# Two moves of the probability transposes in an attention and mixture-of-experts kernel: the fourth behind output projection and turn of rows, the first two behind the third head's scores

**Profile.** How to read it: one execution, slowest core, us unless ns; L and a number is a source line. 1 busy time by engine, 2 the same in 40 slices (tenths; PEclk the granted TensorE clock), 3 DMA queues, 4 the chain that set the end, 5 groups by cost and what they waited for, 6 DMA issues and landing times.

```text
span 1044.8 us, 19588 instructions
## 1 busy us (share of the span) xinstructions
PE 1004.9 (96%) x6990; PEld 924.7 (89%) x6990; DVE 750.9 (72%) x2115; ACT 662.8 (63%) x1415; POOL 400.0 (38%) x484
## 2 busy tenths in 40 slices
PE   6899999999999999999999999999999999999995
PEld 5788878888879898888898799999999999999985
DVE  5787867787776787677877754438745788778895
ACT  5887667777766776677776743225334666666683
POOL 4555453445464445453555500000370222322232
PEclk9999999999999999999999999999999999999998
DMA  9500000000000000000000216565673232232221
GB/s 294 142 1 16 2 16 16 16 2 16 16 1 16 16 17 1 16 1 16 17 11 11 97 41 217 212 220 210 205 248 78 50 53 42 41 61 42 36 46 21
DMA packets 51376, 67.44 MB, mean 65 GB/s; under 512 B 9168, under 2 KB 47056, under 8 KB 50128
## 3 DMA queue, kind: packets, MB, share of 16 engines
q1 hardware_dynamic: 44128, 56.74, 17.0%
q0 software_dynamic: 7152, 9.46, 5.6%
HBM read 42.79 MB, written 23.40 MB: 63 GB/s over the span
## 4 chain that ended last, share of the span: by engine, by line
PE 71%; issue 10%; DVE 8%; POOL 5%; ACT 5%; DMA 1%; SPq 0%; POOLq 0%; DVEq 0%; ACTq 0%
PE scores L1478 6%; PE scores L1479 5%; PE scores L1480 5%; PE shared L1478 5%; PE shared L1480 5%; PE shared L1479 5%; PE flip L1565 5%; PE summed L1478 4%; PE summed L1479 4%; PE summed L1480 4%; PE mixed L1478 4%; PE mixed L1479 3%; PE mixed L1480 3%; PE flip L1478 3%; PE flip L1480 3%
## 5 line engine op out<-in xcount | busy, mean ns | idle before, releaser
L544 POOL TENSOR_TENSOR probs<-probs,rinv 128x256 f32<-128x256 f32 (+3 forms) x252 | 178.3, 738 | 174.0 <-DVE rinv L1012 174.0
L988 DVE CUSTOM_DVE_ANT_0 probs<-scores,mask 128x256 f32<-128x256 f32 (+3 forms) x252 | 118.9, 488 | 72.1 <-issue 72.1
L677 ACT ACTIVATE probs<-probs,nbias,rq 128x256 f32<-128x256 f32 (+3 forms) x252 | 163.9, 652 | 0.2 <-DVE nbias L1005 0.2
L612 POOL DMA_INDIRECT out<-y,meta x39 | 66.0, 1693 | 187.8 <-DVE y L1304 180.5
L521 POOL TENSOR_TENSOR rq<-ssq,power 128x4 f32<-128x4 f32 x80 | 82.4, 1030 | 94.0 <-DVE ssq L997 94.0
L906 DVE TENSOR_TENSOR pT_lo<-flip,pT_hi 128x512 fp32r<-128x512 f32 x160 | 103.7, 681 | 20.0 <-ACT pT_hi L683 19.9
L906 DVE TENSOR_TENSOR ew_lo<-resident,ew_hi 128x1024 fp32r<-128x1024 f32 (+3 forms) x114 | 112.8, 992 | 1.3 <-ACT ew_hi L691 1.0
L683 ACT ACTIVATE pT_hi<-flip 128x512 fp32r<-128x512 f32 x160 | 88.5, 595 | 22.3 <-PE flip L1565 21.9
L691 ACT ACTIVATE ew_hi<-resident 128x1024 fp32r (+6 forms) x114 | 97.7, 872 | 4.7 <-PE shared L1480 2.6
L1478 PE MATMUL scores<-kT_hi,qT_lo 128*128 128x128 f32 (+3 forms) x256 | 88.0, 344 | 8.0 <-DVE rowmax L988 7.2
L691 ACT ACTIVATE h_hi<-h 128x512 fp32r<-128x512 f32 (+1 forms) x96 | 53.6, 559 | 62.0 <-DVE h L1039 62.0
(11 more groups left out here) (248 smaller groups left out, 3311.1 us busy)
## 6 DMA issues: line engine op xcount, KB each, us to landing
resident<-experts SPq DMA_DIRECT2D x9, 1920.0 KB, 8.2
slots_dram<-rows_out SPq DMA_DIRECT2D x2, 2120.0 KB, 19.5
xb<-x2n_dram SPq DMA_DIRECT2D x16, 256.0 KB
out<-y SPq DMA_DIRECT2D x16, 256.0 KB
xb<-slots_dram SPq DMA_DIRECT2D x16, 256.0 KB
x_tok<-x SPq DMA_DIRECT2D x16, 128.0 KB, 2.2
probs<-Wq SPq DMA_DIRECT2D x8, 256.0 KB, 5.6
x_dram<-rows_out SPq DMA_DIRECT2D x16, 128.0 KB, 1.7
```

The lines of the kernel that those rows point to most:

```text
L544: pool.tensor_tensor(row, row, scale, ALU.mult).then_inc(s_probs, 1)
L612: pool.indirect_dma_start(out=out, out_offset=bass.IndirectOffsetOnAxis(ap=meta[:, r, EXPERTS:META].bitcast(mybir.dt.int32), axis=0), in_= ...
L677: nc.scalar.activation(row, row, ACT.Exp, bias=nbias[:, u, h:h + 1], scale=rq[:, s % KV, h:h + 1], accum_out=rowsum[:, u, h:h + 1]).then_i ...
L988: nc.vector.tensor_tensor_reduce(out=probs_of(s, h), in0=scores[p % 2][:, 0:n_keys], in1=mask[:, SEQ - n_keys:SEQ], scale=1.0, scalar=-3.0 ...
```

**Timings so far.**

- time, median of 3 runs: 1046.44 us (1046.4 to 1049.65)
- profiled execution, own time: 1046.63 us
- its span: 1044.8 us
- PE (TensorE matmul): 1004.9 us busy, 96%
- DVE (VectorE): 750.9 us, 72%
- ACT (ScalarE): 662.8 us, 63%
- POOL (GpSimd): 400.0 us, 38%
- mean granted TensorE clock: 0.995 of full speed

**Reference program.**

```python
x = x + attn(layernorm(x), Wq, Wk, Wv, Wo, gq, gk)
x = x + ffn(layernorm(x), w_router, wg, wu, wd, sg, su, sd)

# attn: 16 query heads, 4 key/value heads, head size 128
q = rms_norm((x @ Wq).reshape(B, S, 16, 128), gq)
k = rms_norm((x @ Wk).reshape(B, S, 4, 128), gk)
v = (x @ Wv).reshape(B, S, 4, 128)
a = softmax(causal(einsum('bqhd,bkhd->bhqk', q, repeat(k, 4)) * 128 ** -0.5))
return einsum('bhqk,bkhd->bqhd', a, repeat(v, 4)).reshape(B, S, 2048) @ Wo

# ffn: 8 experts of inner size 640, the best 2 per token by sigmoid scores,
# weighted by their share; 2 more experts that all tokens pass
```

**Modification.** Only TensorE's order of work in the loop over attention steps changes. The scores of head 2 come before flips 0 and 1, those of head 3 stay behind them. Flip 2 comes behind the fills of `middle` also in the steps with `g == KV - 1`. Flip 3 comes behind output projection and `late` (the turn of the next tile's rows), right before the mixes. The steps with `wraps` (last head of a sequence's last tile) keep their four scores ahead of all flips. The work behind the loop is as it was.

```diff
--- before.py
+++ after.py
@@ -1652,25 +1652,28 @@
                     scores_of(s, 3)
                 for f in early(s):
                     fill(f)
+                if not wraps:
+                    scores_of(s, 2)
                 for j in range(min(keys, 2)):
                     flip_tile(m, j)
                 if not wraps:
-                    scores_of(s, 2)
                     scores_of(s, 3)
                 if g < KV - 1:
                     for f in middle(s):
                         fill(f)
                 elif t:
                     project_out(t - 1, g)
-                for j in range(2, keys):
-                    flip_tile(m, j)
                 if g == KV - 1:
                     for f in middle(s):
                         fill(f)
-                elif t:
+                for j in range(2, min(keys, 3)):
+                    flip_tile(m, j)
+                if g < KV - 1 and t:
                     project_out(t - 1, g)
                 for f in late(s):
                     fill(f)
+                for j in range(3, keys):
+                    flip_tile(m, j)
                 for j in range(keys):
                     mix(m, j)
             s, z = ALL_STEPS - 2, ALL_STEPS - 1
```

**After the run.** The kernel now needs 0.55% less time.

| | before | changed |
|---|---|---|
| time, median of 5 runs | 1047.29 us (1046.4 to 1049.65) | 1041.51 us (1041.47 to 1041.95) |
| ratio | | 0.9945, 95% interval 0.9934 to 0.9957 |
| profiled execution, own time | 1046.63 us | 1041.47 us |
| its span | 1044.8 us | 1039.7 us |

What follows compares the result with a forecast made beforehand. TensorE was taken to bound the attention stretch (busy 146.05 of 150 us), so only its waits could change. 1046.4 - 2.3 - 1.5 - 1.5 + 1.6 + 0.5 = 1043.2 us, range 1039.5 to 1047.5 us.

Steps and rivals of the forecast that it cites:

- The wait of the mixes: Last-head-group steps with four keys: mixes stop waiting for low parts once the query projection precedes flips 3 and 4; 2.3 us gained.
- The wait of the fourth flip for its bank: Some six waits of the fourth flip for its bank, 0.50 us in one step, covered by output projection; 1.5 us gained.
- The wait for GpSimd's rows: First flip, now behind one more head's scores, waits less for GpSimd's scaled rows; at most 0.7 us each, 1.5 us together.
- The new wait on row maxima: Third head's scores need the first row maximum sooner; 0.1 us more in some 16 steps, 1.6 us lost.
- The late fourth flip on ScalarE: Evicting the fourth flip fits within three mixes (2.1 us) but holds back ScalarE's second exponential; 0.5 us lost.
- the way to the other side, 1050 us: Late fourth flip pushes ScalarE's work into the next step, 0.4 us in 16 steps, gains gone; slower by over 0.3%: 0.11.

**Why the prediction was right, and which of its terms were mis-sized.**

The prediction was 1043.2 us in a range of 1039.5 to 1047.5 us, and the kernel took 1041.51 us. Direction, main mechanism and the first place among the terms were right, and the size was short: it forecast a gain of 3.2 us from its start of 1046.4 us, and 5.8 us were measured. The time came out nearer than that by luck, as its start lay 0.9 us below the later median of the kernel before (1047.29 us).

**Main cause.** A flip is the transpose of the probabilities of one block of keys, numbered from 0; ScalarE copies its high part and VectorE subtracts to get the low part. A mix is the product of both with the values, and a step with two, three or four keys is one whose flips and mixes have that many blocks of keys. In the steps of a tile's last key/value head TensorE made flips 2 and 3 first and the query projection behind them, while ScalarE's fixed order copies the projection first. ScalarE stood for the projection with finished flips beside it, and the mix that needs the flips' low parts came to wait. With the projection moved ahead of these flips alone, the kernel took 1043.06 us, ratio 0.9951 (0.9934 to 0.9967), and its seven steps of that kind, four with three keys and three with four, shortened by 5.2 us; with that part alone undone in the changed kernel it took 1046.41 us, ratio 0.9986 (0.9976 to 0.9995). With ScalarE's order turned round instead, and TensorE's kept, it took 1040.72 us, ratio 0.993 (0.9914 to 0.9947), and the same seven steps shortened by 5.8 us. Either engine's order can be changed to meet the other's; what costs the time is that they differ.

The Trainium skill, "PSUM — Partial Sum Buffer", section "Engine vs sequencer instructions", says that ScalarE's queue is strictly first in, first out. The traces agree: ScalarE stood 2.46 us for the projection while two flips came to be done, and took them right behind it.

**The wait of the mixes, counted as 2.3 us.** The prediction said that the mixes waited for low parts which ScalarE's order made late, in four places of the weight-load queue (0.95, 0.97, 0.35 and 0.96 us), and that these waits go. The mechanism was right; the term was mis-sized, because places were missed. That queue held seven waits of 0.95 to 0.97 us in the last head's steps, 6.7 us in all, and the prediction had three of them. Its 0.35 us lay in a three-key step of the third head, and there the wait is still 0.33 us in the changed kernel. The prediction spoke of four-key steps alone, though four of the seven have three keys. In the matmul stream there were 4.4 us in 8 waits, of which 3.7 us went. The seven steps, cut out whole, won 5.3 us, 1.13 us each with four keys and 0.47 us each with three; less the bank's share, told next, that is an estimated 4.4 us for this term. A wait cost its step more than the idle time that the profile gives: with ScalarE's order turned, three-key steps lost a wait of 0.54 us and became 0.82 us shorter.

**The wait of the fourth flip for its bank, counted as 1.5 us.** The prediction said that the fourth flip waited for its PSUM bank, 0.50 us in one step, and that the output projection now takes this up. The 0.50 us is the third flip's wait, which stays (0.53 us in the changed kernel). The fourth flip's is the one behind it in the weight-load queue:

```profile
162.19 0.42 PEld L1565 LDWEIGHTS flip<-ident,probs 128*128 128x128 f32 x4 [0.18 <-DVE pT_lo L906]
```

The late fourth flip has an effect of its own in the first head's steps with four keys, 0.14 us each, 0.42 us in all. So for the part that the prediction named, the term was more than three times too large. More comes in the four-key steps of the last head, where both flips waited for the bank (0.22 and 0.18 us) and the query projection takes that up: there the changed kernel won 1.13 us a step, and the one with only ScalarE's order turned, in which these bank waits stay, 0.85 us. By this difference the bank gave some 0.85 us in the three steps, and 1.3 us with the 0.42 us, both estimates. The sum of the term came out about right, by luck.

**The wait for GpSimd's rows, counted as 1.5 us.** The first flip waited for rows that GpSimd scales, and the prediction gave back part of that, as one head's scores now stand ahead of it. The wait shrank by 2.1 us, but by the steps nothing was gained. The timeline of the kernel before, matmul stream, in a two-key step of the last head:

```profile
363.69 1.09 PE L1565 MATMUL flip<-ident,probs 128*128 128x128 f32 x8 [0.88 <-POOL probs L544]
```

and of the changed kernel, in the same step and in the one behind it (first the matmul stream, then the weight-load queue):

```profile
360.11 1.09 PE L1565 MATMUL flip<-ident,probs 128*128 128x128 f32 x8 [0.53 <-POOL probs L544]
...
367.30 0.19 PEld L1478 LDWEIGHTS scores<-kT_hi,qT_lo 128*128 128x128 f32 x1 [0.29 <-DVE rowmax L988]
```

The flips wait 0.35 us less, because one head's scores now stand ahead of them. In the next step these scores come to wait 0.29 us for the first row maximum, which VectorE makes late. Over the kernel -1.45 us in the last head's four steps with two keys stand against +1.55 us in the four behind. With the scores moved alone, the kernel took 1046.71 us, ratio 0.9991 (0.9982 to 1.0001).

**The new wait on row maxima, counted as 1.6 us.** The prediction expected 0.1 us more in each of some 16 steps, as the third head's scores need the first maximum sooner. The waits of the matmul stream on row maxima grew by 0.5 us (4.4 to 4.9 us), and the cost in length, 1.55 us, sits in the four steps that follow the last head's two-key ones. Taken together, this and the term before came to nothing both in the prediction (-1.5 + 1.6 us) and on the chip (-1.45 + 1.55 us).

**The late fourth flip on ScalarE, counted as 0.5 us, and the way to the other side, 1050 us.** The prediction feared that the late flip pushes ScalarE's work into the next step. Neither came: no step with a late fourth flip, other than the first head's that won, changed by more than 0.09 us. (The 1050 us did not follow from their own terms either: 0.4 us in each of 16 steps is 6.4 us, which gives 1052.8 us with the gains gone and 1049.6 us with them kept.) What decides it is ScalarE's wait for the mix at the start of a step, the room in which its late work can end. Before, between 40 and 600 us:

```profile
ACT oT_hi L688 <- PE mixed L1480: 53.6, 48, 2.8
```

and in the changed kernel:

```profile
ACT oT_hi L688 <- PE mixed L1480: 41.7, 49, 1.8
```

12 us of room were used up. A late fourth flip stands in ten steps, and behind each of them ScalarE still waits, but in some only just. The smallest such wait, at the same place before and in the changed kernel (timeline, ScalarE):

```profile
177.72 0.60 ACT L688 ACTIVATE oT_hi<-mixed 128x512 fp32r<-128x512 f32 x1 [1.53 <-PE mixed L1480]
...
176.01 0.60 ACT L688 ACTIVATE oT_hi<-mixed 128x512 fp32r<-128x512 f32 x1 [0.16 <-PE mixed L1480]
```

Of 1.53 us of room 0.16 us are left. The late flip cost nothing here; with how much more work a cost would begin was not tried.

**What stays open.** The change without its main part kept 1.4 us by medians where its steps show 0.14 us less in all, or 0.58 us without the first two steps, and with the scores moved alone it was 1.15 us by medians against 0.49 us. The runs of the kernel before spread over 3.5 us in that series, and no run separates this; whether moving the scores helps beyond what the steps show stays open. In the changed kernel the part behind attention took 0.65 us longer; in the other two kernels that won in attention it was 1.0 us (projection moved alone) and 0.6 us (ScalarE's order turned), and in the two that did not it was 0.2 and -0.1 us. Most of it is one wait of TensorE, 182 us behind the last attention step's scores, for rows of the experts' input that a DMA loads. In the changed kernel:

```profile
760.12 0.66 PE L1589 MATMUL shared<-ident,xb 128*128 128x128 f32 x4 [0.25 <-DMA xb<-x2n_dram]
```

In the two others that won it is 0.72 and 0.28 us, and in the kernel before and the two that did not win it isn't there. Counted from the last attention step's scores, this turn of rows begins 0.46, 0.89 and 0.44 us later in the three than in the kernel before. Why the load lands later in them was not tried.

**What to carry to other kernels.**

Where one engine makes several results and another takes them in a fixed order, lay the two programs side by side and look for a pair that stands in opposite orders: the sign in a profile is a consumer that waits for one result while a finished one lies beside it (2.46 us for the projection, two flips ready), and a third engine that waits behind it. Either side can be turned, as both were here.

Size such a change by whole steps, from the first instruction of one to that of the next, and over all steps of the kind, not by a few single waits: here three of seven equal waits were counted, and a step that became 0.36 us shorter made the one behind 0.33 us longer. An engine that still waits at the end of each step has room for later work, as much as its smallest such wait.

**What the runs showed of the hardware.**

With the projection moved alone, one step of the profiled execution (the second tile's last head) was 1.53 us longer, though the change does not touch it. The windows view of that kernel (length, busy us of each engine, then the granted clock of TensorE):

```profile
60.00:69.00 9.00, 7.20 (x51) 6.45 (x49) 7.80 (x26) 7.86 (x19) 5.31 (x6) 1.00 0.00 1
69.00:71.00 2.00, 1.87 (x12) 1.87 (x13) 0.61 (x2) 1.04 (x2) 1.04 (x2) 0.70 0.03 8
71.00:73.00 2.00, 2.00 (x11) 2.00 (x11) 2.00 (x4) 0.73 (x3) 0.00 (x0) 0.50 0.02 4
73.00:76.00 3.00, 3.00 (x17) 2.61 (x16) 2.89 (x16) 0.66 (x2) 2.74 (x5) 0.97 0.00 0
```

and its matmul stream:

```profile
69.13 1.39 PE L1565 MATMUL flip<-ident,probs 128*128 128x128 f32 x8 [1.93 <-POOL probs L544]
...
70.53 0.41 PE L1479 MATMUL scores<-kT_lo,qT_hi 128*128 128x256 f32 x1
```

TensorE had stood 1.93 us for GpSimd, and from there its granted clock was 0.70 of full speed and then 0.50, that is the lower of its two levels, 1.2 GHz, until about 73 us. Eight flips took 1.39 us instead of 1.09, and a matmul of 256 columns 0.41 us instead of 0.28. In the kernel before and in the one with ScalarE's order changed the same wait was 1.92 and 1.93 us long and the clock stayed at 1.00. Up to this place TensorE's program is the same in the three kernels, so the same order of work had the dip in one execution and not in two others. It made this execution's step 1.53 us longer, a quarter of the effect that was to be measured; the kernel's other runs of that series took 1042.27 to 1043.10 us beside the 1043.99 us of this one. The Trainium skill, "TensorE: Matmul & The Clock Gate", section "What's actually happening", names 1.2 GHz as the clock after idle time and 2.4 GHz as that of a busy TensorE; the 0.50 in the row agrees with it.
